# The first attention's key splits behind their slot's pieces, and its column maxima dealt anew over the slots

**Trace summary.** How to read it: one execution, slowest core, us unless ns; L and a number is a source line. 1 busy time by engine, 2 the same in 40 slices (tenths; PEclk the granted TensorE clock), 3 DMA queues, 4 the chain that set the end, 5 groups by cost and what they waited for, 6 DMA issues and landing times. The chain is left out here.

```text
span 3592.9 us, 88112 instructions
## 1 busy us (share of the span) xinstructions
PE 3008.9 (84%) x34164; PEld 2123.8 (59%) x34164; DVE 2302.9 (64%) x3329; ACT 2072.3 (58%) x2759; POOL 1280.1 (36%) x706
## 2 busy tenths in 40 slices
PE   3699998999989999884339899999999999999756
PEld 1265565555555555563234677777777777777555
DVE  6366666666665666657886777777777777777301
ACT  2476766666666766662234666666666666666211
POOL 6122222222222222213340555555555555555211
PEclk9799999999999999996659999999999999999778
DMA  1322223222222222222013211111111111110234
GB/s 38 75 73 69 72 72 72 72 72 72 72 66 65 72 71 68 68 50 83 0 29 128 102 50 46 44 44 44 44 44 44 44 47 54 46 48 20 68 112 131
DMA packets 138032, 223.95 MB, mean 62 GB/s; under 512 B 22391, under 2 KB 98968, under 8 KB 136505
## 3 DMA queue, kind: packets, MB, share of 16 engines
q1 hardware_dynamic: 135257, 215.00, 20.9%
q0 software_dynamic: 2528, 5.12, 0.5%
HBM read 119.59 MB, written 22.21 MB: 39 GB/s over the span
## 5 line engine op out<-in xcount | busy, mean ns | idle before, releaser
L2230 POOL TENSOR_TENSOR probs_lo<-probs,probs_hi 125x896 f16<-125x896 f32 x384 | 733.9, 1911 | 740.5 <-ACT probs_hi L2064 740.5
L1041 DVE TENSOR_REDUCE maxima<-psum 112x1 f32<-112x496 f32 (+1 forms) x1024 | 517.5, 545 | 263.6 <-PE psum L820 261.7
L2058 ACT ACTIVATE probs<-shifted,mask_bias 125x896 f32<-125x896 f32 x384 | 400.1, 1042 | 488.6 <-DVE shifted L2105 483.6
L1145 POOL TENSOR_TENSOR kc<-kc,krs 128x1536 f32<-128x1536 f32 x64 | 220.5, 3445 | 792.0 <-ACT krs L978 792.0
L1965 PE MATMUL psum<-rows_hi,probs_hi 125*128 125x129 f16 x2688 | 479.1, 222 | 18.1 <-POOL probs_lo L2230 11.3
L994 ACT ACTIVATE probs<-psum 124x896 f32<-124x896 f32 x384 | 355.8, 927 | 236.7 <-PE psum L806 236.6
L1969 PE MATMUL psum<-rows_hi,probs_lo 125*128 125x129 f16 x2688 | 477.8, 221 | 0.0
L1967 PE MATMUL psum<-rows_lo,probs_hi 125*128 125x128 f16 x2688 | 477.0, 220 | 0.0
L2152 DVE CUSTOM_DVE_ANT_0 masked<-psum,bias_row 128x1500 bf16<-128x1500 f32 x224 | 385.4, 1720 | 142.2 <-PE psum L1922 131.7
L2105 DVE TENSOR_TENSOR shifted<-psum,shift 125x896 f32<-125x896 f32 x384 | 417.4, 1087 | 60.8 <-PE psum L1950 60.4
L2064 ACT ACTIVATE probs_hi<-shifted,mask_bias 125x896 f16<-125x896 f32 x384 | 394.3, 1027 | 0.0
(11 more groups left out here) (370 smaller groups left out, 5427.1 us busy)
## 6 DMA issues: line engine op xcount, KB each, us to landing
key_stack<-key_hi SPq DMA_DIRECT2D x512, 96.0 KB
key_stack<-key_lo SPq DMA_DIRECT2D x256, 96.0 KB
rows<-in_ctx_dram SPq DMA_DIRECT2D x32, 750.0 KB
bias_row<-bias_scratch SPq DMA_DIRECT2D x32, 750.0 KB, 4.0
rows_raw<-in_ctx_dram SPq DMA_DIRECT2D x96, 248.0 KB
w<-in_L_ffn_w_dram SPq DMA_DIRECT2D x16, 1024.0 KB, 7.7
q_hi_scratch<-q_stage_hi SPq DMA_DIRECT2D x4, 1792.0 KB, 5.7
q_lo_scratch<-q_stage_lo SPq DMA_DIRECT2D x4, 1792.0 KB, 9.5
```

Source lines behind the costliest of these rows:

```text
L1041: last = v.tensor_reduce(k.maxima[:, m, c:c + 1], k.bank(maxima_bank(m, b), (0, TT), hi - lo, lo), AX.X, ALU.max)
L2058: a.activation(k.probs[j % 2][0:CH1, :, :].rearrange("p h c -> p (h c)"), src, ACT.Exp, bias=bias, scale=SCALE1 / (UP * UP)).then_inc(p_do ...
L2230: g.tensor_tensor(k.probs_lo[j % 3][:, :], k.probs[j % 2][0:CH1, :, :].rearrange("p h c -> p (h c)"), k.probs_hi[j % 3][:, :], ALU.subtrac ...
```

**Old kernel.**

- time, median of 3 runs: 3592.78 us (3591.92 to 3597.97)
- the profiled execution: time, span: 3594.67 us, 3592.9 us
- TensorE busy, span: 3008.9 us (84%)
- VectorE busy, span: 2302.9 us (64%)
- ScalarE busy, span: 2072.3 us (58%)
- granted TensorE clock, mean: 0.928 of full speed
- TensorE busy, 100 to 1640 us (first attention): 1361.18 of 1540 us, clock 0.93
- VectorE, ScalarE, GpSimd busy, same stretch: 910.46, 1022.66, 372.31 us

**Computes.**

```
b, s1, _ = x.shape                       # 32, 56
y_dca = y[:, -16:, :];  y_main = y[:, :-16, :]          # 16 and 1484 rows
q = _ln((x @ Wq + bq).reshape(b, s1, 16, 16), qn_w, qn_b)
k = _ln(y_main @ Wk + bk, ...); v = y_main @ Wv + bv    # 16 heads of 16
ctx = softmax(q @ k^T / 4) @ v
ctx = ctx + the same attention over the 16 y_dca rows, with weights of its own
out = ctx @ Wo + bo
```

**Patch.** The split of the keys' halves stays in slots 2 and 6, but VectorE now does it after the slot's own pieces rather than ahead of them. The maxima are dealt anew over slots 4 to 8 so that slot 6 has one (M3.2) where it had three. The order of the maxima among themselves, their number and all other pieces are as they were.

```
-          4: (["W0.2", "M1.0"], ["C.0", "M1.1", "M1.2"]),
-          5: (["W1.0", "M2.0"], ["Y.0", "M2.1", "M2.2"]),
-          6: (["W1.1", "M3.0"], ["SD.0", "M3.1", "SD.1", "M3.2"]),
-          7: (["W1.2", "M4.0"], ["WD.0", "M4.1", "M4.2"]),
-          8: (["T.0", "M5.0", "T.1"], ["M5.1", "T.2", "M5.2"]),
+          4: (["W0.2", "M1.0", "M1.1"], ["C.0", "M1.2", "M2.0"]),
+          5: (["W1.0", "M2.1", "M2.2"], ["Y.0", "M3.0", "M3.1"]),
+          6: (["M3.2", "W1.1"], ["SD.0", "SD.1"]),
+          7: (["W1.2"], ["WD.0", "M4.0", "M4.1"]),
+          8: (["T.0", "M4.2", "T.1"], ["M5.0", "T.2", "M5.1", "M5.2"]),
...
                         if j == SUMS_AT and not (part == "first" and odd == 0):
                             read_sums(batch - 1)
-                        if j in HALVES_AT and not (part == "last" and odd):
-                            split_keys(batch + 1, HALVES_AT.index(j))
                         for side in range(2):
                             for name, b in slot0(part, odd, j, side):
                                 if reader0(name) != "a":
                                     piece(part, pair, odd, name, b, batch)
+                        if j in HALVES_BEHIND and not (part == "last" and odd):
+                            split_keys(batch + 1, HALVES_BEHIND.index(j))
```

More of the change, by code:

```diff
@@ L645 @@
           11: (["V0.0", "R.0", "R.1"], ["V0.1", "V0.2"])}
-SUMS_AT, RSTD_AT, HALVES_AT, DCA_AT = 0, (0, 4), (2, 6), 7
+SUMS_AT, RSTD_AT, HALVES_BEHIND, DCA_AT = 0, (0, 4), (2, 6), 7
 EARLY = ("T", "K0", "V0")
```

**Estimate beforehand.** TensorE was taken to bound the first attention. Per pair 4.75 + 3.1 - 2.0 = 5.9 us, about 90 us over 15.5 pairs, taken as 82 us: 3511 us, 8 times in 10 between 3475 and 3556 us.

**After the run.** Run time went down by 2.6%.

The changed kernel takes 3505.14 us (median of 4 runs, 3501.12 to 3508.72) against 3595.38 us for the kernel before (4 runs, 3591.92 to 3608.86). The ratio is 0.9742, 95% interval 0.9723 to 0.9762. The profiled execution took 3506.95 us, with a span of 3505.2 us and a mean granted clock of 0.936.

The account below looks back on a forecast made before the run.

Parts of the forecast that it names:

- The wait would go: First attention, slot 6: TensorE's idle 2.73 us (even batch) and 2.02 us (odd) before the third maximum is taken away.
- The removed waits, 4.75 us a pair: Slot 6, first attention: taking the split off TensorE's wait removes 4.75 us of waits per pair of batches.
- The new waits, 2.0 us a pair: Added short waits: 0.3 us in slot 4; around slots 5 and 6 up to 0.9 us (even), 0.5 us (odd).
- The low clock, 3.1 us a pair (48 us), cut by 8 us to be safe: Slot 7, behind the wait: 1.7 us lost to low clock in the even batch, about 1.4 us in the odd.
- That idle time is what lowers the clock: Assumed: TensorE's idle time in slot 6 brings slot 7's lower granted clock, 0.68 over 5.31 us.

**Why the prediction was right, and which of its sizes were off.**

The main cause of the measured outcome is one wait in slot 6, the seventh of the 12 slots into which the work on a batch is divided; two batches, an even and an odd one, are a pair and one turn of the loop. TensorE had filled both maxima banks and idled 2.73 us in the even batch and 2.02 us in the odd one, while VectorE split keys between two reductions. Without that wait two things come back: 49.7 us of waits (71.5 to 21.8 us over the stage) and 37.5 us of TensorE's busy time, because the work behind the wait no longer runs at a low clock. Less 3.0 us by which the waits at the loop's turn grew, they are nearly all of the 86.3 us by which the first attention became shorter, and so of the 90.2 us between 3595.38 and 3505.14 us.

- **The wait would go.** Right. The waits ahead of the maximum fell to 0.86 and 0.24 us. The prediction gave the credit to the split standing off this wait and to the new deal together. Each alone is nearly enough: the new deal alone took 3504.69 us, the moved split alone 3513.88 us. It is the order "reduction, split, reduction that TensorE waits for" that costs, and either part breaks it. The moved split alone leaves a wait of 1.0 us a batch for the high part of the keys, 30.2 us in all, where the new deal leaves 21.8 us of short ones; in the medians it is 9.2 us slower.
- **The removed waits, 4.75 us a pair.** Right: 15 waits of 2.7 us and 15 of 2.0 us stood there, 71.5 us with the small ones, where the sum had 73.6 us (15.5 pairs).
- **The new waits, 2.0 us a pair.** Mis-sized, on the high side. One pair shows 1.4 us: 0.16 and 0.86 us in the even batch, 0.16 and 0.24 us in the odd one. The even batch's wait behind the reading of Y (a projection that VectorE adds to the result) came out as reckoned (0.9 us), the odd batch's did not: 0.24 us against 0.5 us. Over 15.5 pairs this is 9 us more gain.
- **The low clock, 3.1 us a pair (48 us), cut by 8 us to be safe.** The sum's remaining 40 us met 37.5 us, but by luck in part. Before, 25 of the 30 waits in slot 6 had a low clock behind them, not all, and together 112.6 us at half clock, which is an estimated 56 us of lost work, not 48: about 1.6 us in an even batch, where the prediction had 1.7 us, and 2.2 us in an odd one, where it had 1.4 us. All of this went. But part of it was lost again at the turn of the loop, which the prediction had no term for. TensorE waits 2.5 to 4.3 us there in both kernels; 6 of 13 waits were followed by a low clock before and all 13 after, and the time at half clock rose from 23.9 to 64.9 us, an estimated 20 us of work. That the cut of 8 us came near the difference of the two errors is chance.
- **That idle time is what lowers the clock.** This was taken for granted in the prediction, and the runs bear it out. With the wait kept and two matmuls (1.88 us) put into it, the kernel took 3553.75 us beside 3587.78 us, and the first attention was 37.5 us shorter although TensorE did more. The slot behind the wait then ran at a granted clock of 1.00, with a DMA traffic of 134 GB/s, nearly the 153 GB/s at which it had run at 0.68. With a wait put back into the changed kernel, TensorE's busy time rose by 20.6 us for the same matmuls. The profile's levels are 1.00 and 0.50 (0.50 from 937 to 940 us, right behind a wait of 2.73 us), which are 2.4 and 1.2 GHz. The Trainium skill (TensorE: Matmul & The Clock Gate, "Part 1: The HAM clock gate") names the same two levels: "the default state is throttled, and activity releases the throttle". It also says that the monitor runs freely and does not start with the kernel. By that, the same idle time may cost a stretch of low clock or nothing, as it meets the monitor; the trace agrees, since the wait put back into the even batches, 2.61 us at one and the same place, was followed by a low clock 8 times in 15.

The steps nearly balanced. The waits brought 49.7 us where the sum had 42.6 us (15.5 pairs of 4.75 - 2.0 us), the clock 37.5 us where it had some 40 us, and the loop's turn took 3 us: 90.2 us gained where 82 us were forecast, and 3505 us beside 3511 us.

What stays open is why the turn of the loop, whose waits grew only from 40.6 to 43.6 us, is followed by a low clock every time in the changed kernel. The trace does not tell. The shorter turn may bring it to another phase of the monitor; no run tested this. Nor does a run show what TensorE waits for at the turn itself: no engine or transfer of the profile releases it.

**What to carry to other kernels.**

When an engine has a long operation that nothing waits for, look at what stands behind it in its own queue. With two banks in turn, the third filling waits for the long operation if that stands ahead of the first filling's reading: deal fewer fillings to that place or put the operation behind them. One of the two is enough, since both cure the same wait. Here an idle time of TensorE of 2 to 3 us cost its own length plus, on average, an estimated 1.9 us of work at a low clock behind it (112.6 us at half clock behind 30 waits; a single one had up to 6.8 us at 0.50, an estimated 3.4 us). Part of that share, 20 of 56 us, was lost again at another idle time. Where a wait can't be removed, matmuls put into it save the clock: two useless ones gained 34 us. Useful work moved there should do no worse; no run tested it.

**What the runs showed that was not expected.**

Forty small matmuls more in each batch's code made an untouched stage slower. With the idle time of slot 6 filled by 11 repeats of a group of 4 matmuls instead of one, the first attention gained 43.0 us, but the rest of the kernel lost 112.6 us (2088.0 against 1975.4 us): in the second attention TensorE waited 18 times, 59.0 us in all, between 2200 and 3000 us for nothing but its own instructions, and the instruction queue moved 346 packets instead of 220. With 2 or 4 wide matmuls (128x512, f32) in their place it moved 227, and those waits were not there. That the size or place of the program did this was argued from these rows, not isolated. Whoever adds instructions for an experiment should compare the stages and not only the totals.

The f32 matmul of 128x512 appears as two records and took about 0.9 us (3.60 us for four), which is why a fill of slot 6's idle time that was meant for 2.0 us was 3.6 us long.
